# Two graph attention layers on one core: the second layer's preparation moved into the layer's own block, and its partial sums added on ScalarE

### What is the reference?

```python
# layer 0
h = jnp.maximum(_layernorm(x, axis=-1), 0.0)
x = x + dot_product_attention(q=h, k=x2, v=v, mask=adj)      # 8 heads
# layer 1
h = jnp.maximum(_layernorm(x, axis=-1), 0.0)
# W: (8, 512, 64), a: (8, 128, 1)
hw = jnp.einsum('nf,kfp->knp', h, W)
f1 = jnp.einsum('knp,kp->kn', hw, a[:, :64, 0])
f2 = jnp.einsum('knp,kp->kn', hw, a[:, 64:, 0])
e = jax.nn.leaky_relu(f2[:, :, None] + f1[:, None, :], negative_slope=0.2)
e = jnp.where(adj[None, :, :] > 0, e, -1e16)
att = jax.nn.softmax(e, axis=-1)
x = x + concat_heads(jnp.einsum('knm,kmp->knp', att, hw))
```

### Which lines change?

`prepare1` is gone; its work is at the head of `attend1`, in the same block, in buffers that the layer uses later (`z`, `f_bc`, `f_low`, the mask tiles, `w_sb`). All 32 turned tiles of h are kept. VectorE makes W a once (`weights_of_f`), and TensorE makes f1 and f2 of a tile as h (W a) in PSUM (`f_of`), so the dots of VectorE are gone. Seven of the 32 products by W run among the turns, the other 25 after f, while the first scores are made; four exponential pieces of tile 0 and one of tile 1 are taken among those products. In the layer, the four partial sums of a row are added by two activations of ScalarE with an accumulator (`add_sums`) and no longer by a reduction of VectorE.

```diff
-                dve.wait_ge(s["exp"], u.at(8, 0))
-                nc.vector.tensor_reduce(rsum[:, h2, :], rs[:, v8:v8 + 2, :], AX.X, ALU.add).then_inc(s["sums"], 1)
-                dve.wait_ge(s["sums"], u.at(2, -1))
+                dve.wait_ge(s["summed"], u.at(2, 0))
                 nc.vector.reciprocal(rinv[:, h2, :], rsum[:, h2, :]).then_inc(s["sums"], 1)
...
+            def add_sums(u):
+                if not u.exists(-1):
+                    return
+                h2 = (u.j - 1) % 2
+                act.wait_ge(s["exp"], u.at(8, 0))
+                if u.exists(-3):
+                    act.wait_ge(s["added"], u.at(1, -2))
+                for sub in range(SUB):
+                    four = rs[:, (2 * u.j - 2) % 8 + sub, :]
+                    nc.scalar.activation(four, four, ACT.Copy, accum_out=rsum[:, h2, sub:sub + 1])\
+                        .then_inc(s["summed"], 1)
...
                     if b == 5:
                         copy_o(u)
+                        add_sums(u)
...
+            load_rows_of_x()                      # SyncE
+            store_products(0, AHEAD)              # AHEAD = 6
+            store_f()
+            sp.wait_ge(c["th"], NT)
+            sp.wait_ge(c["hw"], 2)
             load_head(0, 0)
+            for t in range(4):
+                sp.dma_start(mask[:, t, :], mask_dram[t]).then_inc(mask_in[t], 16)
+            store_products(AHEAD, 16)
+            sp.wait_ge(c["hw"], 16)
             load_head(0, 1)
+            store_products(16, NT)
...
+            def f_of(t):                          # TensorE
+                if t == 0:
+                    pe.wait_ge(c["wa"], 4)
+                pe.wait_ge(c["ht"], t + 1)
+                for i in range(D // P):
+                    mm = pe.matmul(f_ps[:, t * 2 * H:(t + 1) * 2 * H], ht(t)[:, i * P:(i + 1) * P],
+                                   wa[:, i].rearrange("p e k -> p (e k)"), start=(i == 0), stop=(i == D // P - 1),
+                                   skip_group_check=True)
+                mm.then_inc(c["f"], 1)
...
+            for t in range(NT):
+                turn_rows(t)
+                if t % 5 == 4:
+                    product(t // 5)
+                if 16 <= t < NT - 1:
+                    f_of(2 * (t - 16))
+                    f_of(2 * (t - 16) + 1)
+            f_of(NT - 2)
+            f_of(NT - 1)
+            product(AHEAD)
+            pe.wait_ge(c["f1"], 1)
...
+            for t in range(AHEAD + 1, NT):
+                product(t)
+                if t == 11:
+                    fill(Unit(-4, 2), 4)
+                if t == 14:
+                    fill(Unit(-4, 3), 3)
+                if t == 24:
+                    fill(Unit(-4, 3), 4)
+            walk(pe, body, 0)
...
+            for t, (later, span) in enumerate(stats_order()):    # VectorE
+                if t >= 4:
+                    dve.wait_ge(c["th"], t - 3)
+                nc.vector.tensor_scalar(xn[:, t % 4, :], x_tile(t), mean[:, t:t + 1], rstd[:, t:t + 1],
+                                        ALU.subtract, ALU.mult).then_inc(c["xn"], 1)
+                for t2 in later:
+                    stats(t2)
+                if span is not None:
+                    statistics(nc, dve, c, span, st, mean, work, rstd)
+                if 9 <= t < 13:
+                    weights_of_f(t - 9)
...
+                if u.fixed is not None and 2 * u.fixed + c in (2, 3):
+                    dve.wait_ge(hw_done, 8 * (2 * u.fixed + c) + 8)
...
+            for t, (_, span) in enumerate(stats_order()):        # ScalarE
+                copy_h(t)
+                if t % 5 == 4:
+                    copy_hw(t // 5)
+                if span is not None:
+                    std(span)
+            for t in range(AHEAD, NT):
+                copy_hw(t)
+                if 22 <= t < 26:
+                    exp(Unit(-4, 3), 2, t - 22)
+                if t == 28:
+                    exp(Unit(-4, 3), 3, 0)
+            act.wait_ge(c["v_made"], NT)
+            walk(act, body, 0)
```

More of the change, by code:

```diff
@@ L168, in _ @@
                 mm.then_inc(s["tq"], 1)
[L171 to L312, removed]
-                if t:
-                    copy_hw(t - 1)
-                if span is not None:
-                    std(span)
-            copy_hw(NT - 1)
-            act.wait_ge(s["v_made"], NT)
-        @block.tensor
-        def _(pe):
-            pe.wait_ge(w_in, 16 * (D // P))
-            def turn(t):
-                pe.wait_ge(s["xn"], t + 1)
-                if t >= 2:
-                    pe.wait_ge(s["ht"], t - 1)
-                for c in range(D // P):
-                    mm = pe.transpose(th[:, t % 2, c * P:(c + 1) * P], xn[:, t % 4, c * P:(c + 1) * P], ident[0][:])
-                mm.then_inc(s["th"], 1)
-            def product(t):
-                pe.wait_ge(s["ht"], t + 1)
-                if t >= 2:
-                    pe.wait_ge(s["v_made"], t - 1)
-                for c in range(D // P):
-                    mm = pe.matmul(hw[:, t % 2, :], ht[:, t % 2, c * P:(c + 1) * P], w_sb[:, c, :],
-                                   start=(c == 0), stop=(c == D // P - 1))
-                mm.then_inc(s["hw"], 1)
-            for t in range(NT):
-                turn(t)
-                if t:
-                    product(t - 1)
-            product(NT - 1)
-            pe.wait_ge(s["f"], 2 * NT)
-            for j in range(2):
-                mm = pe.transpose(tf[:, j, :], f1[:].rearrange("p k t -> p (k t)")[:, j * P:(j + 1) * P], ident[0][:])
-            mm.then_inc(s["tf"], 1)
@@ L850, in _, with attend1 @@
             walk(act, body, 4, made=True)
-def attend1(nc, x_in, x_out, v_dram, v_sb, mask, mask_in, mask_dram, ident, stack2, sem, f_dram, part_dram, f2):
+def attend1(nc, x_in, x_out, v_dram, v_sb, mask, mask_in, mask_dram, ident, stack2, sem, f_dram, part_dram, f2, early,
+            early_in, w_sb, w_in, a):
     EK, EW = 4, N // 4
@@ L860, in attend1 @@
     UP = 2 * GROUPS
+    E = early.shape[1]
+    AHEAD = 6
     with ExitStack() as ctx:
@@ L863, in attend1 @@
         z = sb("z", [P, 4, N], F32)
-        pt = sb("pt", [P, PT, 512], F32)
+        hw_sb = sb("hw_sb", [P, 4, D], F32)
         o_sb = sb("o_sb", [P, 2, 2 * P], F32)
@@ L870, in attend1 @@
         rinv = sb("rinv", [P, 2, 2], F32)
-        f_bc = sb("f_bc", [P, 2, N], F32)
+        f_bc1 = sb("f_bc1", [P, N], F32)
         f_low = sb("f_low", [P, 2, N - QTR], F32)
@@ L875, in attend1, with pt, x_tile, ht @@
         ones16 = sb("ones16", [35, P], BF16)
+        st = sb("st", [P, NT, 6], F32)
+        mean = sb("mean", [P, NT], F32)
+        work = sb("work", [P, 6, NT], F32)
+        rstd = sb("rstd", [P, NT], F32)
+        f1 = sb("f1", [P, H, NT], F32)
+        wa = sb("wa", [P, D // P, 2, H], F32)
+        f_bc = (early[:].rearrange("p t d -> p (t d)"), f_bc1[:])
+        def pt(b, n=1):
+            b %= PT
+            return (w_sb if b < 4 else hw_sb)[:, b % 4:b % 4 + n, :]
+        spare = mask.rearrange("p m n -> p (m n)").bitcast(F32).rearrange("p (t d) -> p t d", d=D)
+        x_late, xn, a_bc, prod = spare[:, 0:8], spare[:, 8:12], spare[:, 12:14], spare[:, 14:16]
+        x_mid = z[:, 0:2, :].rearrange("p m (t d) -> p (m t) d", d=D)
+        h_places = ((f_low[:, 0, :], 2), (f_bc1[:], 8), (f_low[:, 1, :], 6), (z[:, 2, :], 8), (z[:, 3, :], 8))
+        free = z[:, 1, :]
+        f_rows = free[:, 0:512].rearrange("p (e j n) -> p e j n", e=2, j=2)
+        rest = free[:, 512:1024].rearrange("p (e j n) -> p e j n", e=2, j=2)
+        f_parts = free[:, 1024:1408].bitcast(BF16).rearrange("p (e j n) -> p e j n", e=3, j=2)
+        def x_tile(t):
+            return early[:, t, :] if t < E else x_mid[:, t - E, :] if t < 24 else x_late[:, t - 24, :]
+        def ht(t):
+            for place, n in h_places:
+                if t < n:
+                    return place[:, t * D:(t + 1) * D]
+                t -= n
         t_ps = ctx.enter_context(nc.psum_tensor("d_t_ps", [P, 4, 512], F32))
@@ L878, in attend1 @@
         s_ps = ctx.enter_context(nc.psum_tensor("d_s_ps", [P, 2, 512], F32))
+        th, f_ps, hw = t_ps[:, 0:2, :], t_ps[:, 2, :], o_ps
+        tf = t_ps[:, 3, 0:2 * P].rearrange("p (j n) -> p j n", j=2)
+        c = {n: sem("c_" + n) for n in ("stats", "norm", "std", "rstd", "xn", "th", "ht", "hw", "hw_sb", "v_made", "prod",
+                                        "wa", "a_in", "f", "f1", "f2", "tf", "f_rows", "parts", "f_out")}
+        hw_done = c["hw"]
+        x_got = [sem(f"c_x_in{i}") for i in range(len(SPANS))]
+        v_out = [sem(f"c_v_out{r}") for r in range(4)]
+        x_t = x_in.rearrange("(t p) d -> p t d", p=P)
+        v_t = v_dram.rearrange("(t p) d -> t p d", p=P)
         s = {n: sem("d_" + n) for n in (
-            "masked", "exp", "leaky", "turned", "evac", "pv", "o_copied", "o_turned", "added", "sums", "filled",
+            "masked", "exp", "leaky", "turned", "evac", "pv", "o_copied", "o_turned", "added", "sums", "summed", "filled",
```

(160 more changed lines are left out.)

### What did one profiled run look like?

How to read it: one execution, slowest core, us unless ns; L and a number is a source line. 1 busy time by engine, 2 the same in 40 slices (tenths; PEclk the granted TensorE clock), 3 DMA queues, 4 the chain that set the end, 5 groups by cost and what they waited for, 6 DMA issues and landing times. The chain is left out here.

```text
span 4856.7 us, 140557 instructions
## 1 busy us (share of the span) xinstructions
PE 4713.8 (97%) x46594; PEld 2728.5 (56%) x46594; DVE 4586.6 (94%) x5370; ACT 3825.4 (79%) x5894; POOL 1220.7 (25%) x5135
## 2 busy tenths in 40 slices
PE   6999999999999999999897999999999999999999
PEld 3444444444444444444445666666666666666666
DVE  8999999999999999999788999999999999999998
ACT  5888866666666666666527999999999999999998
POOL 2555555555555555555300000000000000000000
PEclk8999999999999999999998999999999999999999
DMA  8555543323333243232322212321124211232120
GB/s 332 175 184 181 179 117 80 71 67 86 98 74 77 65 97 89 68 83 65 118 95 104 78 58 77 128 76 69 58 78 136 77 59 63 82 128 78 58 76 26
DMA packets 257485, 474.80 MB, mean 98 GB/s; under 512 B 52064, under 2 KB 150880, under 8 KB 232848
## 3 DMA queue, kind: packets, MB, share of 16 engines
q1 hardware_dynamic: 257424, 474.07, 32.4%
HBM read 406.42 MB, written 67.57 MB: 98 GB/s over the span
## 5 line engine op out<-in xcount | busy, mean ns | idle before, releaser
L796 ACT ACTIVATE b_z<-b_z,b_nm 128x1024 f32<-128x1024 f32 x1024 | 1168.3, 1142 | 545.2 <-POOLq L605 544.1
L747 DVE CUSTOM_DVE_ANT_0 b_z<-b_s_ps,mask 128x1024 f32<-128x1024 f32 x1024 | 1206.0, 1214 | 156.4 <-PE b_s_ps L628 155.2
L1152 ACT ACTIVATE d_z<-d_z,d_mx 128x1024 f32<-128x1024 f32 x1024 | 1176.1, 1149 | 105.8 <-DVE d_mx L1102 105.8
L1172 ACT ACTIVATE d_pt<-d_t_ps 128x1024 f32<-128x1024 f32 x1024 | 1043.6, 1019 | 32.2 <-PE d_t_ps L1019 32.2
L1019 PE MATMUL d_t_ps<-ident,d_z 128*128 128x128 f32 x8192 | 1035.6, 277 | 33.9 <-ACT d_pt L1172 26.9
L628 PE MATMUL b_s_ps<-b_k,b_q 64*32 64x512 f32 x16384 | 1019.2, 598 | 11.3 <-DMA b_q<-queries 6.8
L1019 PEld LDWEIGHTS d_t_ps<-ident,d_z 128*128 128x128 f32 x8192 | 885.2, 141 | 240.3 <-issue 174.6
L1035 PE MATMUL d_o_ps<-d_pt,v 128*64 128x256 f32 x8192 | 997.7, 385 | 0.2 <-ACT d_pt L1172 0.2
L759 DVE STREAM_TRANSPOSE b_z<-b_z 128x1536 f32<-128x1536 f32 x512 | 908.3, 1774 | 5.0 <-ACT b_z L796 5.0
L1084 DVE SCALAR_TENSOR_TENSOR d_z<-d_f_low,f,d_f_bc 128x3072 f32<-128x3072 f32 x256 | 874.2, 3415 | 1.9 <-DMA d_f_low<-f 1.9
L1102 DVE CUSTOM_DVE_ANT_0 d_z<-d_z,mask,d_mx 128x3072 f32<-128x3072 f32 x256 | 873.6, 3413 | 0.2 <-DVE d_z L1084 0.2
(11 more groups left out here) (91 smaller groups left out, 3024.0 us busy)
## 6 DMA issues: line engine op xcount, KB each, us to landing
mask<-masks SPq DMA_DIRECT2D x128, 1024.0 KB, 6.7
mask<-masks SPq DMA_DIRECT2D x384, 256.0 KB, 6.8
b_adj<-in_adj SPq DMA_DIRECT2D x32, 2048.0 KB, 9.1
masks<-mask SPq DMA_DIRECT2D x128, 256.0 KB, 4.1
b_q<-queries SPq DMA_DIRECT2D x256, 64.0 KB, 2.5
d_f_bc<-f SPq DMA_DIRECT2D x8, 2048.0 KB, 7.1
d_f_low<-f SPq DMA_DIRECT2D x8, 1536.0 KB, 10.8
b_k<-in_keys SPq DMA_DIRECT2D x8, 1024.0 KB, 5.5
```

Of the source, the lines that this page charges most:

```text
L747: nc.vector.tensor_tensor_reduce(out=z[:, sl, g, :], in0=s_ps[:, bank:bank + 2, :].rearrange("p b n -> p (b n)"), in1=mask[:, slot, g, :], ...
L796: nc.scalar.activation(z[:, sl, g, :], z[:, sl, g, :], ACT.Exp, bias=nm[:, sl, g:g + 1], accum_out=rs[:, sl, g:g + 1]).then_inc(s["exp"], 1)
L1152: nc.scalar.activation(zc, zc, ACT.Exp, bias=mx[:, v8, 1:2], scale=-1.0, accum_out=rs[:, v8, e:e + 1]).then_inc(s["exp"], 1)
L1172: nc.scalar.activation(pt[:, b % PT - 1:b % PT + 1, :], t_ps[:, b % 4 - 1:b % 4 + 1, :], ACT.Copy).then_inc(s["evac"], 1)
```

### How fast was the old version?

| what | before |
|---|---|
| median of three runs | 4856.4 us |
| the profiled execution's own time | 4858.52 us |
| its span | 4856.7 us |
| PE busy | 4713.8 us (97%) |
| DVE busy | 4586.6 us (94%) |
| ACT busy | 3825.4 us (79%) |
| POOL busy | 1220.7 us (25%) |
| mean DMA rate over the span | 98 GB/s |
| granted TensorE clock, mean | 0.99 |

### What was predicted before the run?

VectorE was taken to pace layer 1, with TensorE's chain a little shorter; 4856.4 us minus 24 us in the loop and 1 us in the preparation gave about 4832 us, range 4812 to 4855.

### Faster or slower?

The kernel needs nearly the same time, 0.26% more.

| what | before | after |
|---|---|---|
| median time | 4854.87 us (11 runs, 4852.15 to 4859.56) | 4867.42 us (11 runs, 4864.78 to 4870.36) |
| span of the profiled execution | 4856.7 us | 4866.2 us |
| PE busy | 4713.8 us | 4741.1 us |
| DVE busy | 4586.6 us | 4497.3 us |
| ACT busy | 3825.4 us | 3869.5 us |

The ratio is 1.0026 (95% interval 1.0017 to 1.0034): the change makes the kernel slower by a quarter of a per cent, about 12.5 us. VectorE does 89 us less, and the time goes up.

A forecast was written before the change was run, and what follows sets the result against it.

The forecast's parts named there:

- the loop: Layer 1, paced by VectorE: a unit falls from 17.72 to about 17.53 us, so 126 units give back about 24 us.
- the preparation: Work before layer 1's first turn of scores: nets about zero to 2 us gained, entered as 1 us in the sum.
- two small activations: ScalarE in layer 1: both with accumulator reads cost 0.4 to 0.6 us per unit, fitting into 0.69 us idle.
- The way in which the time was said to come out slower: Layer 1: activations cost ScalarE over 1 us, so it paces at about 17.8 us per unit; about 4872 us; slower 0.13.
- The passes of f: TensorE in the preparation: 256 added 16-column passes at about 0.11 us each, near 27 us in all.
- work that the prediction had taken as unchanged: TensorE in the preparation: the change does not shorten the products; 32 took 118 us before, 25 take about 90 us.
- mostly hidden: VectorE in the preparation: it loses the dots, about 85 us busy but mostly hidden, and gains about 10 us for W a.
- The wait behind the loads: Preparation: about 6 us of waiting where masks and stores of products queue behind the first head's loads.
- 5 us later: End of the preparation: first turn of scores near 2590 us, 5 us later than before.
- the turned rows and f: Preparation: both expected by about 2494 us, before head loads by 2500 and the 25 remaining products.
- some 6 us further on: VectorE at the first turn: two score tiles and most of a third lie ready, putting it some 6 us ahead.

### Why was the prediction wrong?

The prediction was 4832 us, faster by 24 us in the loop and by about nothing in the preparation. The time is 4867.42 us against 4854.87 us, slower by about 12.5 us.

**The loop was right, in mechanism and size.** It was said that VectorE paces layer 1, that taking the small reduction off it brings a unit from 17.72 to about 17.53 us, and that two small activations fit into ScalarE's idle time at 0.4 to 0.6 us. Measured are 17.52 us and 0.38 us. With the sums moved alone, and the old preparation kept, the kernel took 4834.26 us against 4858.9 us on the same chip, 24.6 us less. The way in which the time was said to come out slower, ScalarE pacing the loop, did not happen.

**The passes of f were mis-sized: said near 27 us, measured 42.1 us.** This is the step that failed: f = h (W a), 256 narrow passes added to TensorE, was priced at 0.11 us a pass. The row it was taken from has four 64-column passes in 0.59 us, which is 0.15 us each and 38 us for 256; how 0.11 us came out of it was not said. At the higher clock 0.11 us is nevertheless right: sixteen passes take 1.85 us right behind a product, and the next instruction starts 1.71 us after the first of them. What was missing is the clock. In the new preparation f stands in a stretch of 16-column passes and short turns, and there the granted clock is 0.67 on average, so that many groups of sixteen take 3.4 us. Cutting f to a quarter of its passes shortened the stretch from VectorE's first statistics to the first turn of scores by 42.1 us, to 177.3 us against 180.1 us before the change; its mean granted clock rose from 0.81 to 0.90, and the kernel took 4832.01 us against 4858.9 us for the kernel before on the same chip.

**The lower clock also slowed work that the prediction had taken as unchanged.** Products went from 118.2 to 126.3 us and turns from 20.5 to 27.3 us of busy time. When the order alone was changed, eight instead of three products among the second half of the turns, the granted clock of that stretch went from 0.67 to 0.89, f fell to 30.2 us, and the kernel took 13.6 us less than the changed one (both taken by their ratio to the kernel before). So about a third of the 39.3 us by which the preparation grew goes away by order alone. By an estimate from the rows, 256 passes at 1.71 us for sixteen are 27.4 us; then the lower level has 14.7 us of f, 8.1 us of the products and 6.8 us of the turns, about 30 of the 55.4 us by which TensorE's busy time grew, and f's own 27.4 us are work that was added to the engine that paced the preparation already.

**What was taken off VectorE did not pay for f.** The prediction saw this ("mostly hidden"): VectorE's 141 us in the old preparation ran beside TensorE's products, and 77 us remain. The new preparation did shorten TensorE's idle time, from 45.4 to 29.3 us: the first scores, ahead of which TensorE stood 22.5 us before, are now made among the products. That is less than the 55.4 us by which its busy time grew. No run took the dots alone off VectorE, so what that is worth by itself was not measured.

**The wait behind the loads was said to be 6 us, and is 11.5 us**, 2.0 us for the mask and 9.5 us for the store of a product that stands behind 7.5 MB on its queue. With these stores on a queue of their own the first turn came 7.7 us earlier, and the kernel took about 6 us less, by the ratios again; that difference is not clear of the intervals.

These four terms are the miss in the preparation: counted from VectorE's first statistics, the first turn was said to come 5 us later and came 39.3 us later, and f (15 us over its price), the products (8.1 us), the turns (6.8 us) and the waits (5.5 us) make 35.5 us, beside the 34.3 us that were missed. Most of it shows early: the turned rows and f were said to be done by about 2494 us, and they were done at 2519 us.

**That VectorE would stand some 6 us further on at the first turn was also too much.** Two score tiles and part of a third were ready, but the fourth slot of scores held turned rows until the last product, and VectorE waited 19.6 us for it. From the first turn to VectorE's first reciprocal it took 32.7 us before and takes 31.4 us now: 1.3 us.

The sum by the traces: the preparation 39.3 us longer, VectorE 1.3 us further on, 25.3 us gained in 125 units at 0.20 us, and 0.6 us more at the end: 39.3 - 1.3 - 25.3 + 0.6 = 13.3 us, beside the measured 12.5 us. The main cause of the outcome is the added work of f = h (W a) on TensorE, 42.1 us, at a clock that this work itself brings down: with a quarter of it the stretch was 42.1 us shorter at a clock of 0.90 instead of 0.81. It turns a gain of 25 us into a loss.

What stays open: how the 42.1 us of f split exactly between work and clock was not measured by a run in which the clock stays at its higher level throughout; the order alone brought it to 0.89. Nor did a run part the turns from the 16-column passes, so which of the two brings the clock down more is not shown.

### What carries over to other kernels?

Before work is moved from an engine with hidden time to the one that paces the stage, price it in the place where it will stand: a price at the higher clock held only right behind wide products here, and nearly twice that was paid elsewhere. Passes of only 16 columns took 0.11 us each even at the higher clock, and together with short turns they ran while the clock fell, so that the products behind them took up to 5.7 us instead of 3.6 us; spreading the wide products among them gave back 13.6 us without removing any work. And a small store that a ring of buffers waits for is better not put on a queue behind megabytes of loads: with a queue of its own for it TensorE stood still 7.7 us less, though the gain in the kernel's time, about 6 us, is not clear of the noise.

### What was unexpected of the hardware?

TensorE's granted clock fell without any idle time: over 71.9 us in which the trace has TensorE busy for all 71.9 us, the mean granted clock was 0.67, down in each run of 16-column passes and turns and up again in each product. Sixteen such passes took 1.85 us at 2.4 GHz and 3.43 us at 1.2 GHz (durations of the group), so what bounds such narrow passes slows down with the clock as well. With more wide products among the same passes the mean granted clock was 0.89.

The Trainium skill (TensorE: Matmul & The Clock Gate, Part 1) says that the gate on TensorE's clock has two states and is set by how busy TensorE has been, and warns of idle gaps between bursts. The trace agrees with the two states. Idle gaps are not what this case shows: in the rows between 2458.74 and 2475 us the clock rose and fell again with no idle time in between, so a TensorE that the profile shows as fully busy can still run at the lower level.
